# A new common order of the stages, with 24 filling stages in place of 14

### Which function is being tuned?

```python
h = conv15(x) / sqrt(window_sum(x * x))                  # A: sq, conv*, win, combine
h = h + attention(layernorm(h), Wq, Wk, Wv)              # A: t1, proj, sc*, exp, values, pv, v
h = h + routed_ffn(layernorm(h), wr, w1, w2)             # A: t2, router, up*, rank, ffn_down, fback
h = h + linear_recurrence(layernorm(h), E, Dx, Dy)       # B: t3, dx*, usum, denoms, carry*, gram*, linear, dy*, embed
h = h + top2_of_8_experts(layernorm(h), W1, W2)          # B: t5, logits, ex, gate, gT, gA..gC; X, Y, Z
```

### Which lines change?

Only the list ORDER is replaced. The same stages of computation and set-up stand in another order, which every engine follows. The filling stages are 24 in place of 14: of S nine k and one j (before seven and two), and of A and B fourteen that wait for a result (before five: A1.k1, A0.k2, A1.k2, A2.k2, B0.k5). Ahead of X0.0 stand 18 fills (before 12), behind it six (before two). The fills are these functions of TensorE, which the diff leaves as they are:

```diff
--- before.py
+++ after.py
@@ -75,30 +75,30 @@
 DOWN_BANKS = ((6,), (6,), (6,), (6, 7))
 
 ORDER = """
-    A0.sq S.band A0.conv0a A0.conv0b A0.conv1a A0.conv1b A0.win A0.combine S.k0 A1.sq A1.conv0a A0.norm0 A1.conv0b
-    A0.t1 S.w0 A1.conv1a A0.proj A1.conv1b A0.sc0 A1.win A0.sc1 A0.sc2 A1.combine A1.norm0 S.b0 A1.k1 A0.exp S.k1
-    S.k2 A0.values S.k3 A1.t1 A1.proj A0.pv A1.sc0 A1.sc1 A1.sc2 A0.v A0.norm1 A1.exp A1.values A0.k2 S.k6 S.k7 S.k8
-    A2.sq A0.t2 A1.pv A0.router A1.v A1.norm1 A0.up0 A0.up1 S.b1 A0.ffn_down A1.k2 A0.rank A1.t2 S.b2 A0.fback
-    A1.router A2.conv0a A0.norm2 S.b3 A1.up0 B0.t3 A1.up1 A1.rank A1.ffn_down A1.fback A1.norm2 B0.dx0 B0.dx1
-    B0.usum S.w1 S.w2 A2.conv0b A2.conv1a A2.conv1b B0.denoms B0.carry0 B1.t3 A2.win B0.carry1 S.w3 A2.combine
-    B1.dx0 A2.norm0 B1.dx1 B0.gram0 S.w4 S.w5 B1.usum A2.t1 B0.gram1 A2.proj A2.sc0 B1.denoms A2.sc1 B1.carry0
-    B1.carry1 A2.sc2 S.w6 S.w7 B0.linear A3.sq B1.gram0 B0.norm4 B1.gram1 A2.exp A2.values B1.linear B0.t4 A2.pv
-    B0.dy0 B1.norm4 B0.dy1 A2.v B1.t4 B0.embed B1.dy0 A2.norm1 B0.eback B1.dy1 A2.k2 A2.t2 A2.router B0.norm5
-    B1.embed B1.eback B0.twice6 A2.up0 B0.x5 A2.up1 A2.rank B0.split B0.k5 A2.ffn_down A2.fback B0.t5 B0.logits
-    A3.conv0a B1.norm5 B1.twice6 B0.ex B0.gate B1.x5 B1.split A3.conv0b A3.conv1a A2.norm2 B0.gT A3.conv1b B1.t5
-    B0.gA B1.logits B0.gB B0.gC B1.ex X0.0 B1.gate S.j1 A3.win A3.combine A3.norm0 X0.1 B1.gT S.j3 B1.gA X0.2 B1.gB
-    Y0.0 B1.gC X0.3 B2.t3 Z0.0 X0.4 B2.dx0 B2.dx1 X0.5 A3.t1 B2.usum Y0.1 A3.proj X0.6 A3.sc0 X0.7 Z0.1 B2.denoms
-    X0.8 A3.sc1 B2.carry0 Y0.2 A3.sc2 A3.exp B2.carry1 B2.gram0 B2.gram1 A3.values Z0.2 B2.linear B2.norm4 A3.pv
-    X0.9 A3.v B2.t4 Y0.3 B2.dy0 B2.dy1 Z0.3 X0.10 A3.norm1 B2.embed Z0.4 Y0.4 B2.eback A3.t2 X0.11 A3.router
-    B2.norm5 X0.12 A3.up0 Y0.5 Z0.5 A3.up1 A3.rank B2.twice6 B2.x5 X0.13 Z0.6 A3.ffn_down X0.14 A3.fback B2.split
-    Y0.6 X0.15 Z0.7 A3.norm2 X1.0 Y0.7 X1.1 B2.t5 X1.2 XF0 B2.logits X1.3 Y1.0 B2.ex X1.4 X1.5 Y1.1 X1.6 X1.7 Z1.0
-    B2.gate B2.gT Y1.2 B2.gA B2.gB X1.8 B2.gC Y1.3 B3.t3 X1.9 B3.dx0 Z1.1 B3.dx1 Z1.2 X1.10 Z1.3 B3.usum Z1.4 Y1.4
-    X1.11 X1.12 X1.13 X1.14 B3.denoms X1.15 B3.carry0 Y1.5 Z1.5 B3.carry1 B3.gram0 B3.gram1 B3.linear Y1.6 Z1.6
-    B3.norm4 Z1.7 X2.0 X2.1 Y1.7 B3.t4 X2.2 X2.3 B3.dy0 B3.dy1 XF1 Z2.0 Z2.1 X2.4 X2.5 Y2.0 B3.embed Y2.1 B3.eback
-    X2.6 X2.7 Z2.2 B3.norm5 Z2.3 B3.twice6 Y2.2 X2.8 X2.9 Y2.3 X2.10 X2.11 B3.x5 B3.split Z2.4 Z2.5 X2.12 Y2.4 X2.13
-    B3.t5 Y2.5 B3.logits Z2.6 X2.14 X2.15 Y2.6 B3.ex B3.gate Z2.7 X3.0 X3.1 Y2.7 X3.2 B3.gT X3.3 B3.gA XF2 B3.gB
-    Y3.0 Z3.0 B3.gC X3.4 Z3.1 Z3.2 X3.5 Z3.3 X3.6 Z3.4 Y3.1 Y3.2 Z3.5 X3.7 X3.8 X3.9 X3.10 X3.11 Y3.3 Y3.4 X3.12
-    Z3.6 X3.13 Y3.5 Z3.7 X3.14 X3.15 Y3.6 Y3.7 XF3
+    A0.sq A0.conv0a A0.conv0b A0.conv1a A0.conv1b S.band A0.win A1.sq A1.conv0a A0.combine A0.norm0 A1.conv0b S.w0
+    A1.conv1a A0.t1 A1.conv1b A0.proj A1.win A0.sc0 A0.sc1 A0.sc2 A0.exp A1.combine A1.norm0 S.b0 A1.k1 S.b1
+    A0.values S.k1 S.k2 A1.t1 A0.pv A1.proj A1.sc0 A1.sc1 A1.sc2 A0.v A1.exp A0.norm1 A1.values S.b2 S.b3 S.k3 A0.k2
+    A0.t2 A1.pv A0.router A1.v A0.up0 A0.up1 S.k4 S.k5 A1.norm1 S.k6 A1.k2 A1.t2 A0.ffn_down A0.rank A0.fback
+    A1.router A0.norm2 A2.sq A2.conv0a A1.up0 A1.up1 S.k7 A1.rank B0.t3 A1.ffn_down A1.fback B0.dx0 A1.norm2 B0.dx1
+    B0.usum A2.conv0b A2.conv1a S.k9 A2.conv1b S.k10 S.w1 S.w2 B0.denoms A2.win S.w3 B0.carry0 B1.t3 A2.combine
+    B0.carry1 A2.norm0 A2.k1 B1.dx0 B1.dx1 B0.gram0 S.w4 S.w5 S.w6 B1.usum A2.t1 A2.proj B0.gram1 S.w7 A2.sc0 A2.sc1
+    B1.denoms A2.sc2 B1.carry0 B1.carry1 B0.linear B1.gram0 A3.sq B1.gram1 B0.norm4 B0.k4 A2.exp A2.values B1.linear
+    B0.t4 A2.pv B0.dy0 B0.dy1 B1.norm4 A2.v B0.embed B1.t4 B0.eback B1.dy0 A2.norm1 A2.k2 B1.dy1 B0.norm5 B0.twice6
+    A2.t2 B1.embed B1.eback B0.x5 A2.router B0.split B0.k5 A2.up0 B1.norm5 B0.t5 A2.up1 A2.rank B0.logits B1.twice6
+    B1.x5 A2.ffn_down A2.fback A2.k3 A3.conv0a B1.split B0.ex B0.gate B1.k5 B1.t5 B1.logits A2.norm2 B1.ex B0.gT
+    B1.gate A3.conv0b B0.gA B0.gB B0.gC A3.conv1a B1.gT X0.0 S.j0 A3.conv1b B1.gA A3.win X0.1 A3.combine B1.gB
+    A3.norm0 B1.gC Y0.0 B2.t3 X0.2 A3.k1 B2.dx0 B2.dx1 X0.3 A3.t1 Z0.0 B2.usum A3.proj X0.4 A3.sc0 X0.5 Z0.1 Y0.1
+    X0.6 B2.denoms A3.sc1 B2.carry0 X0.7 B2.carry1 A3.sc2 Y0.2 B2.gram0 B2.gram1 Z0.2 A3.exp A3.values B2.linear
+    B2.norm4 X0.8 A3.pv B2.k4 Y0.3 B2.t4 Z0.3 X0.9 B2.dy0 B2.dy1 A3.v Y0.4 Z0.4 A3.norm1 B2.embed X0.10 B2.eback
+    A3.k2 A3.t2 X0.11 A3.router B2.norm5 B2.twice6 X0.12 Z0.5 A3.up0 Y0.5 A3.up1 A3.rank X0.13 B2.x5 Z0.6
+    A3.ffn_down X0.14 Y0.6 A3.fback X0.15 B2.split Z0.7 A3.norm2 B2.k5 X1.0 Y0.7 X1.1 B2.t5 X1.2 XF0 B2.logits X1.3
+    B2.ex Y1.0 X1.4 X1.5 Z1.0 Y1.1 B2.gate X1.6 X1.7 B2.gT Y1.2 Z1.1 B2.gA B2.gB X1.8 B2.gC Z1.2 Y1.3 Z1.3 B3.t3
+    X1.9 B3.dx0 B3.dx1 Z1.4 Y1.4 B3.usum X1.10 X1.11 X1.12 X1.13 Y1.5 Z1.5 B3.denoms X1.14 B3.carry0 X1.15 Y1.6
+    B3.carry1 B3.gram0 B3.gram1 Z1.6 B3.linear Z1.7 X2.0 Y1.7 B3.norm4 B3.k4 X2.1 X2.2 B3.t4 XF1 X2.3 B3.dy0 B3.dy1
+    Y2.0 Z2.0 B3.embed X2.4 B3.eback Z2.1 Y2.1 B3.norm5 B3.twice6 Z2.2 X2.5 X2.6 X2.7 B3.x5 Y2.2 X2.8 X2.9 B3.split
+    X2.10 Y2.3 Z2.3 Z2.4 X2.11 B3.t5 Y2.4 B3.logits Z2.5 X2.12 X2.13 B3.ex B3.gate Z2.6 Z2.7 Y2.5 X2.14 X2.15 Y2.6
+    X3.0 X3.1 B3.gT Y2.7 B3.gA X3.2 X3.3 XF2 B3.gB Y3.0 B3.gC X3.4 X3.5 X3.6 Z3.0 Z3.1 Z3.2 X3.7 Y3.1 Y3.2 Z3.3 X3.8
+    X3.9 X3.10 Y3.3 Y3.4 Z3.4 Z3.5 X3.11 X3.12 X3.13 Y3.5 Z3.6 X3.14 X3.15 Z3.7 Y3.6 Y3.7 XF3
 """.split()
```

### What did one profiled run look like?

How to read it: one execution, slowest core, us unless ns; L and a number is a source line. 1 busy time by engine, 2 the same in 40 slices (tenths; PEclk the granted TensorE clock), 3 DMA queues, 4 the chain that set the end, 5 groups by cost and what they waited for, 6 DMA issues and landing times.

```text
span 339.5 us, 5358 instructions
## 1 busy us (share of the span) xinstructions
PE 299.6 (88%) x1786; PEld 194.3 (57%) x1786; DVE 213.9 (63%) x817; ACT 156.0 (46%) x365; POOL 111.4 (33%) x133
## 2 busy tenths in 40 slices
PE   8978778787797999659899999988999999998994
PEld 5865445453654785327585557534655675655661
DVE  0165365897989758999653596799724853845222
ACT  2522336214125302322548663385887224669671
POOL 2151102341764513344412022553420331462222
PEclk9999788979979589996959999999999999999999
DMA  8970000000300000000000000000000000000000
GB/s 261 385 282 4 0 0 0 2 1 2 90 1 3 1 2 0 1 0 2 1 0 3 0 0 2 0 3 0 22 2 1 1 2 22 2 0 0 24 1 24
DMA packets 3404, 9.72 MB, mean 29 GB/s; under 512 B 600, under 2 KB 2108, under 8 KB 3120
## 3 DMA queue, kind: packets, MB, share of 16 engines
q1 hardware_dynamic: 2800, 8.61, 7.2%
q10 hardware_dynamic: 576, 0.77, 0.8%
HBM read 8.63 MB, written 0.74 MB: 28 GB/s over the span
## 4 chain that ended last, share of the span: by engine, by line
PE 54%; DVE 27%; issue 9%; POOL 6%; ACT 3%; POOLq 0%; DVEq 0%; ACTq 0%
PE PS L713 10%; PE PS L730 8%; PE PS L445 5%; PE PS L421 4%; POOL roots L1337 4%; PE PS L628 3%; DVE stats L948 3%; PE PS L615 3%; PE PS L458 2%; PE PS L691 2%; PE PS L508 2%; PE PS L427 2%; DVE probs L1095 2%; PE PS L518 2%; DVE u L1164 2%
## 5 line engine op out<-in xcount | busy, mean ns | idle before, releaser
L909 ACT ACTIVATE hid_room<-PS,b1f 128x363 f32<-128x363 f32 x128 | 62.7, 566 | 40.4 <-PE PS L713 27.0
L1337 POOL TENSOR_TENSOR roots<-roots,mhalf 121x6 f32<-121x6 f32 x24 | 35.0, 1458 | 86.4 <-DVE roots L963 61.2
L713 PE MATMUL PS<-x5T,w1s 128*128 128x364 f32 x256 | 56.1, 355 | 2.3 <-ACT hid_room L909 1.6
L713 PEld LDWEIGHTS PS<-x5T,w1s 128*128 128x128 f32 x256 | 41.7, 193 | 18.6 <-issue 9.1
L1433 POOL TENSOR_TENSOR pack<-pack 128x363 f32<-128x363 f32 x28 | 23.6, 844 | 68.8 <-DVE pack L1285 68.8
L730 PE MATMUL PS<-hid_room,pack 128*64 128x363 f32 x256 | 45.3, 478 | 0.0
L1285 DVE SCALAR_TENSOR_TENSOR pack<-PS,pack,gate_room 128x363 f32<-128x363 f32 x32 | 19.0, 592 | 32.9 <-PE PS L730 29.6
L730 PEld LDWEIGHTS PS<-hid_room,pack 128*64 128x64 f32 x256 | 16.3, 136 | 17.9 <-issue 13.7
L445 PE MATMUL PS<-xT,pack 128*64 128x182 f32 x180 | 18.8, 373 | 3.1 <-DVE res L1106 3.1
L445 PEld LDWEIGHTS PS<-xT,pack 128*64 128x64 f32 x180 | 14.8, 159 | 7.3 <-DVE res L1106 3.7
L615 PE MATMUL PS<-u 128*121 128x363 f32 (+2 forms) x72 | 15.9, 372 | 0.3 <-DVE u L1164 0.2
(11 more groups left out here) (242 smaller groups left out, 564.6 us busy)
## 6 DMA issues: line engine op xcount, KB each, us to landing
pack<-in_pack SPq DMA_DIRECT2D x1, 2036.0 KB, 13.4
pack<-in_pack SPq DMA_DIRECT2D x1, 1556.0 KB, 17.1
xnat<-in_x_nat SPq DMA_DIRECT2D x3, 336.0 KB
xT<-in_x_T SPq DMA_DIRECT2D x4, 189.0 KB, 5.8
pack<-in_pack SPq DMA_DIRECT2D x1, 703.0 KB, 9.0
out_dram<-outb SPq DMA_DIRECT2D x4, 168.0 KB
pack<-in_pack SPq DMA_DIRECT2D x1, 609.0 KB, 7.2
pack<-in_pack SPq DMA_DIRECT2D x2, 256.0 KB, 3.9
```

What stands on the lines that cost most here:

```text
L713: last = mm(PS[bank][:, 0:TW], w1s[:, part, e, 128 * c:128 * (c + 1)], x5T[pair % 2][:, h, :], start=(part == 0), stop=(part == 1))
L909: act(hid[:, e % 2, h, c, :], PS[UP_BANKS[HC * UNITS * pair + k]][:, 0:TT], ACT.Gelu, bias=b1f[:, HC * e + c:HC * e + c + 1]).then_inc(ac[ ...
L1337: P.tensor_tensor(s["rstd"][:, :], s["ve"][:, :], mhalf[0:TP, :], ALU.pow).then_inc(ln_rs[n], 1)
```

### How fast was the old version?

| | |
|---|---|
| median of three runs | 342.73 us |
| the profiled execution: its time, its span | 341.34 us, 339.5 us |
| mean granted clock of TensorE | 0.939 |
| busy: TensorE matmuls, weight loads | 299.6 us (88%), 194.3 us |
| busy: VectorE, ScalarE, GpSimd | 213.9, 156.0, 111.4 us |
| chain of waits that ended last: TensorE, VectorE, issue, GpSimd, ScalarE | 54, 27, 9, 6, 3% |

### What was expected?

Before the first expert product, VectorE and GpSimd chains leave gaps that drop TensorE's clock; behind it TensorE is 88 to 98% busy. 342.7 - 7 + 1 + 2.7 = 339.4, called 339.0 us, range 329 to 348.

### What happened to the run time?

Change in run time: +2.0%.

The changed order takes 349.9 us (median, 349.08 to 350.56) against 343.06 us of the old order (medians of four executions each): the ratio is 1.0203, with a 95% interval from 1.0158 to 1.0247. It is slower by 7 us. A ratio compares undisturbed executions alone, so it need not equal the quotient of two medians.

What follows compares the result with a forecast made beforehand.

Steps and rivals of the forecast that it cites:

- the ten further fills and the products shifted into the gaps: Mostly before the first expert product: they avoid half of the clock's loss, 10 us, of which 7 us reaches the end.
- the clock's loss: Slow stretches in the first 180 us or so: 20.7 us lost if every one hung on TensorE alone.
- The fills behind the first expert product: Four added stages where TensorE idles little at full clock: 4.3 us that can only lose, some in waits, charged 2.7 us.
- The fills ahead of the first expert product: Six of the ten added stages, mostly standing in TensorE gaps, charged 1 us.
- The strongest way to the other side: Reordering opens new gaps, clock falls as often, fills paid: about 353 us, half hidden 348; slower by over 1%: 0.19.

### Why was the prediction wrong?

The forecast was 339 us, from 329 to 348; measured were 349.9 us against 343.1. Point by point:

- **That the ten further fills and the products shifted into the gaps avoid half of the clock's loss, and that 7 us of it reaches the end: this step failed, and in its sign.** The time at 1.2 GHz rose from 41 to 61 us. Only the number of fills was counted, not the gaps in which they stand. In the first 70 us, up to A2.conv0a (the head), there is one fill fewer (nine, before ten), and others moved away: ahead of the transpose A0.t2 six filling matmuls stand where there were twelve, TensorE idles for 2.86 us, and A1.pv behind it takes 3.49 us in place of 1.85. The missing fills alone do not explain it: with fifteen filling matmuls there and a gap of 1.05 us A1.pv still took 3.33 us. The head went from 69.0 us at a mean clock of 0.95 to 75.1 us at 0.82. **The new order of this head is the main cause of the slowdown: with the old order up to A2.conv0a and the new one behind it the kernel took 345.6 us, 4.3 us less.**
- **That a better clock pays in the middle: not seen in any profiled execution.** From A2.conv0a to B2.usum the new order does hold the clock better, 0.89 in place of 0.86, and takes 119.7 us in place of 119.3. The old order without its first S fill went through it at 0.83 in 119.2 us. Between these executions the clock of TensorE left no mark on the time. Why is not shown: VectorE is busy there for 90 of 120 us, TensorE for 105. By the Trainium skill's page "TensorE: Matmul & The Clock Gate", section "Terms", the penalty is about the slow time times the share of pulses held back, at half clock one half. By that rule the slow time saved here, 33 - 26 = 7 us, would have given 3.5 us, an estimate; the trace shows none.
- **The fills behind the first expert product, charged at 2.7 us as TensorE work and waits where the clock is full: near in size, by luck, as most of it has another reason.** From B2.usum to the end (the tail) the time grew by 2.7 us, from 151.2 to 153.9. With the five waiting fills taken out it is 151.7 us, and 153.9 to 154.0 in each of four kernels that keep them; that removal alone gave 346.7 us. Four of the five stand in the tail, 4.3 us of TensorE, of which about 0.7 us were paid as work. The other 1.6 us are a slow stretch of some 3.4 us near 260 us, in which eight matmuls of an expert's second product take 2.45 us in place of 1.44. All four traces with the fills have it and none of the four without; why, stays open.
- **The fills ahead of the first expert product, charged at 1 us:** the middle, where most of them stand, grew by 0.45 us with all of the new order. Their own price is open, as no run took them out.
- **The strongest way to the other side** (new gaps, a clock that falls as often, fills paid) was named with 348 to 353 us. The time lies in it, but the clock fell for longer than before, and of the fills' work only a part was paid.

The two parts together explain most of the outcome: with the old head and without the five fills the kernel took 343.0 us, against 342.3 us of the old order beside it. By the ratio of those runs, 1.009 (1.002 to 1.015), 0.2 to 1.5% can still be due to the middle and to the order of the tail. What is not settled is how the head's share splits between the clock and the order of its stages: with two of its gaps filled, its first 31 us took what they take in the old order, and the kernel 347.7 us, while the head still took 72.0 us.

### What carries over to other kernels?

Price a filling matmul by the place where it stands, and measure it there: one filling stage taken out of the old head cost nothing (341.3 us against 342.8), and four added behind the first expert product cost 2.2 us, of which 1.6 us were a slow stretch of the clock some 19 us behind the nearest fill ahead of it. Neither the number of fills nor the mean clock told this. When a reordering of everything misses, cut both traces at a few instants that both have; three windows showed here which thirds of the kernel to swap back.

### What did the runs show of the hardware?

The mean granted clock does not rank these kernels: the old order took 341.3 to 342.4 us at a mean clock of 0.939, and the kernel with the old head and without the five fills took 342.3 us at 0.955. Within one kernel a lower clock mostly went with a longer time: that second kernel took 341.8 to 343.3 us at 0.935 to 0.955, and 346.1 to 350.7 us at 0.923 to 0.926. It is no rule, as executions of the old order at 0.919 took 341.2 to 342.9 us.

The same order also meets different slow stretches from one execution to the next: the head of the changed order was 75.1 us at a clock of 0.82 in one, and 73.9 us at 0.86 in another kernel that only differs behind it.

The clock also fell where TensorE had hardly idled. In the tail of the changed order it was busy for 18.8 of the 20 us from 240 us, with no idle time above 0.75 us, and from 260 us it ran at half clock for some 3.4 us.
